# Which engine turns two query tiles, and where two query projections stand: slots 5 and 9 of an attention and feed-forward kernel

## The chip, the cores and the metric

One core of a Trainium2 chip runs the whole program. The metric is the device time of one execution in microseconds (us), and the kernel before takes 865.94 us, the median of 3 runs (865.91 to 866.72). The engines are TensorE (PE, with its weight loads as PEld), VectorE (DVE), ScalarE (ACT), GpSimd (POOL) and SyncE (SP), which issues the transfers. They run at the same time and meet only at semaphores.

## The reference

```
x = x + layernorm(attention(layernorm(x)))          # x: 4 x 1024 x 256, f32
x = x + layernorm(feed_forward(layernorm(x)))

attention: 16 query heads and 4 key/value heads of 128 (q, k) and 16 (v)
  q, k = rope(x @ wq), rope(x @ wk);  v = x @ wv
  scores = q @ k.T / sqrt(128), allowed where 0 <= i - j < 64, or j < 32 and j <= i - 64
  out = softmax(scores) @ v @ wo
feed_forward: w_up, w_down are 4-bit weights times a scale for each 64, plus a low-rank product
  relu(x @ w_up + b_up + x @ a_up @ b_up) @ w_down + b_down + ...
```

The rope turns pairs of values: out_r = xr * cos - xi * sin, out_i = xr * sin + xi * cos.

## The kernel before

**Chunks and slots.** The 4096 rows are worked in 8 chunks of 512. A chunk has 16 slots; slot n computes one set of scores (four groups of four slots: slots 0 to 3 are key group 0, 4 to 7 group 1, 8 to 11 group 2, 12 to 15 group 3). TensorE does in slot n the scores of set n, the transposes of the probabilities of set n-2, the product with the values of set n-3, and then the jobs that the table `JOBS` lists for that slot (lines 56 to 73). A job is marked NOW (this chunk), NEXT (preparing the next chunk), LAST (the feed-forward and output part of the chunk before) or OLD. All five engines walk the same table in the same order, each in its own program, without overtaking in itself.

**Kinds of jobs.** `rope` projects one query or key tile (six matmuls of 128x512: three passes over two halves of the rows). `ot` transposes the attention output, `wo` is the output projection, `xa` transposes the normalised result, `up` and `down` are the two feed-forward layers, `xn` transposes the next chunk's input. A job's result lies in one of four PSUM banks, `ring`, used in turn; TensorE waits in `claim` until the job four places before has been taken out of its bank.

**A tile's turning.** For a `rope` job ScalarE copies the bank with its halves swapped into `turned` (lines 797 and 798: "the swap"); it may do so only once the tile two before has been turned, since `turned` has two buffers. VectorE multiplies the bank by the cosines into `qrot` or `kall` (line 1019), GpSimd multiplies `turned` by the sines (line 1159), and one of the two adds both (`rotate`: line 1028 on VectorE, line 1202 on GpSimd). The list `ON_POOL` says for which tiles GpSimd does the addition. GpSimd does it at the start of the next slot. VectorE does it in `flush`, in the next slot behind the maxima of that slot's scores, `prob_low` and `sum_parts`. Scores of set 8 (the start of slot 8) wait for the turning of tile ("q", 2, 3), the fourth query tile of the third group.

**Layer norms.** For `wo`, VectorE computes mean and variance from the bank (lines 945 to 955), GpSimd the reciprocal root and the shift (lines 1184, 1188), ScalarE applies them (line 839), and GpSimd adds the residual (line 1177). VectorE then takes the statistics of that sum, half 0 at the end of slot 6 and half 1 in slot 7 behind `flush`; GpSimd needs both for its powers of slots 6 and 7; ScalarE normalises at the end of slot 7, and `xa` of slot 8 transposes it.

**Feed-forward.** For each `up` job ScalarE applies bias and relu (line 823), VectorE rounds it to the high part (line 1051, `x_h`), GpSimd subtracts to the low part (line 1164, `x_l`).

**Names in the rows.** In VectorE's program `nmax` is the maximum of a set (line 900), `p_l` the low part of the probabilities (904), `osum` (915) and `oall` (936) the attention output. In ScalarE's, `prob` is the exponential (772) and `p_h` the high part (779).

Of the kernel before, what the change touches and what calls it, by code (L numbers as in the profile page):

```python
# [48 lines left out]
def rope(*tile):  # L49
    return ("rope", tile)  # L50
# [5 lines left out]
NOW, NEXT, LAST, OLD, SETUP = 0, 1, -1, -2, "setup"  # L56
# [3 lines left out]
    2: [(OLD, ("down", 3)), (NOW, rope("q", 1, 3))],  # L60
    3: [(NOW, rope("q", 2, 0)), (NOW, rope("k", 2))],
    4: [(LAST, ("ot", 0)), (LAST, ("ot", 1)), (NOW, rope("q", 2, 1))],
    5: [(LAST, ("wo", 0)), (LAST, ("wo", 1)), (NOW, rope("q", 2, 2))],
    6: [(NOW, rope("q", 2, 3))],
    7: [(NOW, rope("q", 3, 0)), (NOW, rope("k", 3))],
    8: [(NOW, rope("q", 3, 1)), (LAST, ("xa", 0)), (LAST, ("xa", 1))],
    9: [(LAST, ("up", 0)), (LAST, ("up", 1)), (NOW, rope("q", 3, 2))],
    10: [(LAST, ("up", 2)), (LAST, ("up", 3)), (NOW, rope("q", 3, 3)), (NEXT, ("xn", 0))],
    11: [(NEXT, ("xn", 1)), (LAST, ("down", 0)), (NEXT, rope("q", 0, 0))],
    12: [(LAST, ("down", 1)), (NEXT, rope("q", 0, 1)), (NEXT, rope("k", 0))],  # L70
# [13 lines left out]


ON_POOL = [ROPE_AT[tile] for tile in [
    ("q", 1, 3), ("q", 2, 0), ("q", 2, 1), ("q", 2, 2), ("q", 2, 3), ("q", 3, 0), ("q", 3, 1),
    ("q", 3, 2), ("q", 3, 3)]]


# [1220 lines left out]
```

## Time and profile before

| | |
|---|---|
| runs, median (range) | 865.94 us (865.91 to 866.72) |
| profiled execution, own time | 867.13 us |
| its span, first to last instruction | 865.3 us |
| mean granted TensorE clock | 0.954 |
| PE busy | 750.1 us, 87% |
| DVE busy | 600.8 us, 69% |
| ACT busy | 553.5 us, 64% |
| POOL busy | 467.1 us, 54% |
| chain that ended last | PE 52%, ACT 18%, DVE 14%, issue 9%, POOL 3% |

A busy share is an average over the whole span. What one edit is worth is read where TensorE stands idle, in a timeline of one chunk, from what ended the idle time. The slot starts in TensorE's timeline are the rows of lines 539 and 533, the first of a set of scores. The rows below are of the chunk whose slot 5 starts at 355.17 us.

### The profile page before, as it was taken

The numbers are of one execution on the slowest core, as the hardware profiler recorded it, in microseconds if no ns is written. First come the engines' busy times: TensorE is split into PE (matmuls) and PEld (weight loads), VectorE is DVE, ScalarE is ACT, GpSimd is POOL, SyncE is SP. The second block draws the span as 40 slices with busy tenths as digits, with TensorE's granted clock in tenths as the row PEclk, the third lists the DMA queues.
The fourth block names the chain that finished last, engine by engine and source line by source line (L and its number), as shares of the span: only waits on it lengthen the run. The fifth ranks groups of instructions, "written<-read, shape, count | busy, mean of one in ns | idle before, by whom it ended". The sixth has DMA issues, their size and how long they took to land.

```text
span 865.3 us, 17857 instructions
## 1 busy us (share of the span) xinstructions
PE 750.1 (87%) x5922; PEld 660.6 (76%) x5922; DVE 600.8 (69%) x1289; ACT 553.5 (64%) x1274; POOL 467.1 (54%) x443
## 2 busy tenths in 40 slices
PE   4668779879997999979997999989998999799566
PEld 3456668769886989769786889778886989689456
DVE  5467457875787768776687768876787676875444
ACT  4455547675866866776767776776767676684232
POOL 2344423675657745775567654774667554774121
PEclk9879989999999999999999999999999999999678
DMA  6241201300232112200232122200341113100100
GB/s 210 54 119 27 69 27 29 78 14 1 58 76 51 22 48 46 63 14 1 64 77 47 22 49 58 50 14 1 66 106 18 16 25 69 38 14 14 48 1 25
DMA packets 133517, 39.63 MB, mean 46 GB/s; under 512 B 117392, under 2 KB 131616, under 8 KB 133424
## 3 DMA queue, kind: packets, MB, share of 16 engines
q1 hardware_dynamic: 133424, 38.44, 19.9%
q8 instruction: 52, 0.85, 0.4%
q14 instruction: 41, 0.34, 0.1%
HBM read 15.11 MB, written 4.19 MB: 22 GB/s over the span
## 4 chain that ended last, share of the span: by engine, by line
PE 52%; ACT 18%; DVE 14%; issue 9%; POOL 3%; DMA 2%; SPq 2%; ACTq 0%; DVEq 0%; POOLq 0%
PE ring L580 37%; PE ps_s L543 7%; ACT turned L798 5%; ACT prob L772 4%; ACT turned L797 3%; PE ps_t L553 3%; ACT scratch L839 3%; DVE nmax L900 3%; DVE qrot L1019 2%; DVE st L945 2%; DVE p_l L904 1%; POOL rstd L1184 1%; DMA xa<-in_L_attn_x 1%; ACT p_h L779 1%; PE ps_v L569 1%
## 5 line engine op out<-in xcount | busy, mean ns | idle before, releaser
L1159 POOL TENSOR_TENSOR turned<-turned,cs 128x512 f32<-128x512 f32 x160 | 205.5, 1292 | 169.3 <-ACT turned L798 169.0
L772 ACT ACTIVATE prob<-ps_s,nmax 128x128 f32<-128x128 f32 x512 | 146.3, 370 | 104.3 <-DVE nmax L900 104.0
L1019 DVE TENSOR_TENSOR qrot<-ring,cs 128x512 f32<-128x512 f32 x128 | 88.3, 690 | 100.0 <-ACT turned L798 99.1
L797 ACT ACTIVATE turned<-ring 64x512 f32<-64x512 f32 x160 | 95.2, 595 | 88.6 <-PE ring L580 85.4
L543 PE MATMUL ps_s<-kall,qrot 128*128 128x128 f32 x1024 | 144.7, 285 | 0.0
L543 PEld LDWEIGHTS ps_s<-kall,qrot 128*128 128x128 f32 x1024 | 128.9, 196 | 0.5
L580 PE MATMUL ring<-xt_h,wq_h 128*128 128x512 f32 x256 | 110.5, 431 | 5.7 <-DVE xt_l L1039 4.0
L1184 POOL TENSOR_TENSOR rstd<-vareps,minus_half 128x2 f32<-128x2 f32 (+1 forms) x56 | 42.2, 753 | 122.5 <-DVE vareps L955 122.4
L1164 POOL TENSOR_TENSOR x_l<-scratch,x_h 128x512 fp32r<-128x512 f32 x56 | 71.9, 1285 | 60.0 <-DVE x_h L1051 60.0
L580 PE MATMUL ring<-xt_l,wq_h 128*128 128x512 f32 x256 | 103.8, 405 | 0.0
L580 PE MATMUL ring<-xt_h,wq_l 128*128 128x512 f32 x256 | 103.4, 404 | 0.0
L1202 POOL TENSOR_TENSOR qrot<-qrot,turned 128x512 f32<-128x512 f32 x72 | 93.6, 1300 | 12.2 <-issue 9.1
L904 DVE SCALAR_TENSOR_TENSOR p_l<-ps_t,p_h 128x512 f16<-128x512 f32 x128 | 87.4, 683 | 13.6 <-ACT p_h L779 13.5
L779 ACT ACTIVATE p_h<-ps_t 128x512 f16<-128x512 f32 x128 | 76.3, 596 | 32.0 <-PE ps_t L553 29.6
L553 PE MATMUL ps_t<-id,prob 128*128 128x128 f32 x512 | 80.5, 281 | 18.5 <-DVE p_l L904 17.2
L798 ACT ACTIVATE turned<-ring 64x512 f32<-64x512 f32 x160 | 94.4, 590 | 1.9
L900 DVE TENSOR_REDUCE nmax<-ps_s 128x4 f32<-128x512 f32 x128 | 87.2, 681 | 6.9 <-PE ps_s L543 4.2
L580 PE MATMUL ring<-ot_h,wup_h 128*128 128x256 f32 x256 | 76.8, 300 | 8.2 <-DVE ot_l L1039 8.2
L553 PEld LDWEIGHTS ps_t<-id,prob 128*128 128x128 f32 x512 | 62.1, 146 | 19.5 <-issue 19.5
L580 PE MATMUL ring<-wdn_h,x_h 128*128 128x256 f32 x256 | 74.6, 292 | 0.2 <-POOL x_l L1164 0.2
L580 PE MATMUL ring<-ot_l,wup_h 128*128 128x256 f32 x256 | 73.8, 288 | 0.0
L580 PE MATMUL ring<-ot_h,wup_l 128*128 128x256 f32 x256 | 73.8, 288 | 0.0
(113 smaller groups left out, 1739.6 us busy)
## 6 DMA issues: line engine op xcount, KB each, us to landing
kall<-kall SPq DMA_DIRECT2D x160, 64.0 KB, 2.3
vwin<-vnat SPq DMA_DIRECT2D x144, 38.2 KB, 1.9
xa<-in_L_attn_x SPq DMA_DIRECT2D x8, 512.0 KB, 4.3
scratch<-in_L_attn_x SPq DMA_DIRECT2D x16, 256.0 KB, 2.9
out<-scratch SPq DMA_DIRECT2D x16, 256.0 KB, 2.1
scratch<-in_L_attn_wq SPq DMA_DIRECT2D x4, 512.0 KB, 4.6
oall<-oall SPq DMA_DIRECT2D x14, 128.0 KB, 2.4
cs<-in_tables SPq DMA_DIRECT2D x2, 512.0 KB, 6.9
```

The lines of the kernel that those rows point to most:

```text
L543: mm = pe.matmul(to[:, k, :], qrot[:, g % 2, blk, :, :].rearrange("p r q -> p (r q)"), keys(g, s, k), start=False, stop=True, skip_group_c ...
L553: e = pe.transpose(ps_t[:, k * P:(k + 1) * P], prob[:, m % 2, k, :], id32[:, :])
L580: mm = pe.matmul(to, a[pa], b[pb], start=first and i == 0 and j == 0, stop=last and i == len(terms) - 1 and j == len(PASSES) - 1)
L772: e = nc.scalar.activation(prob[:, n % 2, k, :], ps_s[n % 2][:, k, :], ACT.Exp, bias=nmax[:, n % 2, k:k + 1])
L779: nc.scalar.activation(p_hl[0][:, m % 2, :], ps_t[:, :], ACT.Copy, scale=PSCALE).then_inc(ph_done, 1)
L797: nc.scalar.activation(turned[0:64, n % 2, :], ps[64:128, :], ACT.Copy)
L798: nc.scalar.activation(turned[64:128, n % 2, :], ps[0:64, :], ACT.Copy).then_inc(swapped, 1)
L900: V.tensor_reduce(nmax[:, n % 2, :], ps_s[n % 2][:, :, :], AX_X, ALU.max, negate=True).then_inc(max_done, 1)
L904: V.scalar_tensor_tensor(p_hl[1][:, m % 2, :], ps_t[:, :], PSCALE, p_hl[0][:, m % 2, :], ALU.mult, ALU.subtract).then_inc(pl_done, 1)
L1019: V.tensor_tensor(rotated(n), in_blocks(tile, ring[bank][:, :]), in_blocks(tile, cs[:, (half + label) % 2, 0, :]), ALU.mult).then_inc(take ...
L1159: G.tensor_tensor(turned[:, n % 2, :], turned[:, n % 2, :], cs[:, (half + label) % 2, 1, :], ALU.mult).then_inc(sin_done, 1)
L1202: G.tensor_tensor(rotated(n), rotated(n), in_blocks(ROPE_ORDER[n], turned[:, n % 2, :]), ALU.add).then_inc(rot_done, 1)
```

## The change

Two things are changed. In slots 5 and 9 of the table the query projection stands ahead of the two `wo` jobs and ahead of the two `up` jobs. And the third and the fourth query tile of the third group, ("q", 2, 2) and ("q", 2, 3), leave `ON_POOL`, so that VectorE does their addition.

```
-    5: [(LAST, ("wo", 0)), (LAST, ("wo", 1)), (NOW, rope("q", 2, 2))],
+    5: [(NOW, rope("q", 2, 2)), (LAST, ("wo", 0)), (LAST, ("wo", 1))],
...
-    9: [(LAST, ("up", 0)), (LAST, ("up", 1)), (NOW, rope("q", 3, 2))],
+    9: [(NOW, rope("q", 3, 2)), (LAST, ("up", 0)), (LAST, ("up", 1))],
...
 ON_POOL = [ROPE_AT[tile] for tile in [
-    ("q", 1, 3), ("q", 2, 0), ("q", 2, 1), ("q", 2, 2), ("q", 2, 3), ("q", 3, 0), ("q", 3, 1),
+    ("q", 1, 3), ("q", 2, 0), ("q", 2, 1), ("q", 3, 0), ("q", 3, 1),
     ("q", 3, 2), ("q", 3, 3)]]
```

VectorE, slots 5 and 6 of a chunk, before. Line 1019 is the cosine product of a query tile, 945 to 955 the statistics, with `ring` for those of `wo` and `scratch` for those of the residual sum.

```order
L915 TENSOR_REDUCE osum<-ps_v 128x68
L945 BN_STATS st<-ring 128x6 x2
L949 BN_AGGR mv<-st 128x2 x2
L953 TENSOR_SCALAR minus_mean<-mv 128x2
L955 TENSOR_SCALAR vareps<-mv 128x2
L945 BN_STATS st<-ring 128x6 x2
L949 BN_AGGR mv<-st 128x2 x2
L953 TENSOR_SCALAR minus_mean<-mv 128x2
L955 TENSOR_SCALAR vareps<-mv 128x2
L1019 TENSOR_TENSOR qrot<-ring,cs 128x16x32
L900 TENSOR_REDUCE nmax<-ps_s 128x4
```

The same place after the change:

```order
L915 TENSOR_REDUCE osum<-ps_v 128x68
L1019 TENSOR_TENSOR qrot<-ring,cs 128x16x32
L945 BN_STATS st<-ring 128x6 x2
L949 BN_AGGR mv<-st 128x2 x2
L953 TENSOR_SCALAR minus_mean<-mv 128x2
L955 TENSOR_SCALAR vareps<-mv 128x2
L945 BN_STATS st<-ring 128x6 x2
L949 BN_AGGR mv<-st 128x2 x2
L953 TENSOR_SCALAR minus_mean<-mv 128x2
L955 TENSOR_SCALAR vareps<-mv 128x2
L900 TENSOR_REDUCE nmax<-ps_s 128x4
```

The cosine product of ("q", 2, 2) now stands ahead of both sets of statistics.

VectorE, from the end of slot 6 into slot 7 after the change. Both rows of line 1028 are new; the rest stood in the same order before.

```order
L936 TENSOR_TENSOR oall<-osum,rsum 128x8x2x16
L1028 TENSOR_TENSOR qrot<-qrot,turned 128x16x32
L1019 TENSOR_TENSOR qrot<-ring,cs 128x16x32
L945 BN_STATS st<-scratch 128x6 x2
L949 BN_AGGR mv<-st 128x2 x2
L953 TENSOR_SCALAR minus_mean<-mv 128x2
L955 TENSOR_SCALAR vareps<-mv 128x2
L900 TENSOR_REDUCE nmax<-ps_s 128x4
L904 SCALAR_TENSOR_TENSOR p_l<-ps_t,p_h 128x512
L915 TENSOR_REDUCE osum<-ps_v 128x68
L1028 TENSOR_TENSOR qrot<-qrot,turned 128x16x32
L945 BN_STATS st<-scratch 128x6 x2
```

The first new row stands ahead of the statistics of half 0, the second ahead of those of half 1. On GpSimd the same two additions are gone, one ahead of its power of slot 6, one ahead of that of slot 7.

ScalarE, slot 9, the difference. Line 823 is the relu of the two `up` jobs, 797 and 798 the swap of ("q", 3, 2):

```order
 L772 ACTIVATE prob<-ps_s,nmax 128x128 x4
-L823 ACTIVATE scratch<-ring,bup 128x256 x4
-L797 ACTIVATE turned<-ring 64x512
-L798 ACTIVATE turned<-ring 64x512
+L797 ACTIVATE turned<-ring 64x512
+L798 ACTIVATE turned<-ring 64x512
+L823 ACTIVATE scratch<-ring,bup 128x256 x4
 L779 ACTIVATE p_h<-ps_t 128x512
```

The swap has moved ahead of the relus; VectorE's cosine product ahead of its two casts and GpSimd's sine product ahead of its two subtractions follow it in the same way. SyncE's program is the same in both.

## Rows read from the trace of the kernel before

**Rows 1.** Timeline of TensorE: start us, us, what, count, [idle before <- releaser].
```profile
358.57 0.39 PE L580 MATMUL ring<-wo_h,ot_h 128*128 128x256 f32 x1 [1.54 <-DVE ot_l L1039]
...
361.52 0.40 PE L580 MATMUL ring<-xt_h,wq_h 128*128 128x512 f32 x1
...
362.93 0.28 PE L539 MATMUL ps_s<-mband,id 128*128 128x128 bf16 x2
...
367.88 0.63 PE L553 MATMUL ps_t<-id,prob 128*128 128x128 f32 x4 [0.52 <-DVE p_l L904]
...
374.47 0.28 PE L539 MATMUL ps_s<-mband,id 128*128 128x128 bf16 x2 [2.89 <-POOL qrot L1202]
...
382.50 0.39 PE L580 MATMUL ring<-ot_h,wup_h 128*128 128x256 f32 x1 [1.72 <-DVE ot_l L1039]
...
386.84 0.29 PE L539 MATMUL ps_s<-mband,id 128*128 128x128 bf16 x2
...
398.70 0.50 PE L580 MATMUL ring<-xt_h,wq_h 128*128 128x512 f32 x1 [0.18 <-DVE xt_l L1039]
```

**Rows 2.** Timeline of TensorE, start of slot 8 in the second and last chunk.
```profile
182.45 0.27 PE L539 MATMUL ps_s<-mband,id 128*128 128x128 bf16 x2 [2.87 <-issue]
...
757.48 0.27 PE L539 MATMUL ps_s<-mband,id 128*128 128x128 bf16 x2 [2.87 <-issue]
```

**Rows 3.** Timeline of ScalarE, slots 5 to 9.
```profile
359.88 1.14 ACT L772 ACTIVATE prob<-ps_s,nmax 128x128 f32<-128x128 f32 x4 [0.73 <-DVE nmax L900]
363.22 1.02 ACT L839 ACTIVATE scratch<-ring,nmr,rstd 128x256 f32<-128x256 f32 x2 [2.20 <-POOL nmr L1188]
364.27 0.60 ACT L797 ACTIVATE turned<-ring 64x512 f32<-64x512 f32 x1
...
366.41 0.59 ACT L779 ACTIVATE p_h<-ps_t 128x512 f16<-128x512 f32 x1
...
379.91 0.59 ACT L797 ACTIVATE turned<-ring 64x512 f32<-64x512 f32 x1
...
384.69 1.79 ACT L823 ACTIVATE scratch<-ring,bup 128x256 f32<-128x256 f32 x4
```

**Rows 4.** Timeline of VectorE, slots 5 to 11.
```profile
360.64 0.75 DVE L945 BATCH_NORM_STATS2 st<-ring 128x6 f32<-128x256 f32 x2
...
363.24 0.16 DVE L955 TENSOR_SCALAR vareps<-mv 128x2 f32<-128x2 f32 x1
365.50 0.69 DVE L1019 TENSOR_TENSOR qrot<-ring,cs 128x512 f32<-128x512 f32 x1 [2.10 <-ACT turned L798]
...
368.33 1.24 DVE L936 TENSOR_TENSOR oall<-osum,rsum 128x256 f32<-128x256 f32 x1
...
371.26 0.73 DVE L953 TENSOR_SCALAR minus_mean<-mv 128x2 f32<-128x2 f32 x1
...
371.98 0.68 DVE L900 TENSOR_REDUCE nmax<-ps_s 128x4 f32<-128x512 f32 x1
...
385.58 0.43 DVE L1051 CAST x_h<-scratch 128x512 fp32r<-128x512 f32 x1 [1.07 <-ACT scratch L823]
386.52 1.14 DVE L1051 CAST x_h<-scratch 128x512 fp32r<-128x512 f32 x1 [0.51 <-ACT scratch L823]
...
395.57 0.68 DVE L900 TENSOR_REDUCE nmax<-ps_s 128x4 f32<-128x512 f32 x1
```

**Rows 5.** Groups by line: VectorE's additions; busy us, mean ns of one, idle before.
```profile
L1028 DVE TENSOR_TENSOR qrot<-qrot,turned 128x512 f32<-128x512 f32 x56 | 40.5, 723 | 1.9 <-POOL turned L1159 1.9
```

**Rows 6.** Timeline of GpSimd, slots 5 to 9.
```profile
362.14 0.71 POOL L1184 TENSOR_TENSOR rstd<-vareps,minus_half 128x2 f32<-128x2 f32 x1 [0.88 <-DVE vareps L955]
...
378.35 1.27 POOL L1202 TENSOR_TENSOR qrot<-qrot,turned 128x512 f32<-128x512 f32 x1
...
386.09 1.29 POOL L1164 TENSOR_TENSOR x_l<-scratch,x_h 128x512 fp32r<-128x512 f32 x1 [2.29 <-DVE x_h L1051]
```

**Rows 7.** Stretch of slot 8, chunk of 279 us: PE, PEld, DVE, ACT, POOL busy, PEclk, DMA.
```profile
280.00:284.00 4.00, 4.00 (x24) 3.51 (x23) 2.18 (x4) 3.96 (x9) 3.92 (x5) 0.57 0.00 0
```

## The prediction, as it stood before the changed kernel ran

> **What bounds the kernel now.** I read the page first: TensorE is busy 87% of the span and holds 52% of the chain that ended last, so the question is where it stands idle. The timeline of TensorE in the chunk whose slot 5 starts at 355.17 us answers it [rows 1]: 1.54 us in slot 5, where the first `wo` matmul waits for VectorE's `ot_l`; 0.52 in slot 7 for `p_l`; 2.89 at the start of slot 8, for GpSimd's turning of the fourth query tile; 1.72 in slot 9, where `up` waits for `ot_l`; 0.18 in slot 11 for `xt_l`. The wait at slot 8 stands in all seven chunks after the first, from 2.87 us in the second chunk to 2.87 in the last [rows 2]. The change aims at slots 5, 8 and 9. Between slot 12 and slot 4 TensorE does not wait, so what a chunk wins or loses by slot 12 it keeps. Then I read the timelines of the three other engines for slots 5 to 11, to see who is late once a wait is gone.
>
> **Slot 5, TensorE.** The six matmuls of ("q", 2, 2) last 1.41 us (361.52 to 362.93, rows 1). Put first, they fill the wait for `ot_l`: `wo` still starts at 358.57, and slot 6 starts at 361.47 instead of 362.93, a gain of 1.4.
>
> **Slot 5, the others.** ScalarE's swap of that tile can only follow the exponential of 359.88, which ends at 361.02 [rows 3]; the swap takes 1.2 (two copies of 0.60) and ends at 362.24. VectorE, ready at 360.64 for the `wo` statistics, now has the cosine product in front of them and waits until 362.28. The two sets of statistics took 2.76 (360.64 to 363.40) and were followed by 2.10 of idle time before the cosine product [rows 4]; now they end at 365.64. GpSimd's power and shift take 0.99, from 0.08 behind the statistics, as in [rows 6] and the norm that follows at 363.22. So ScalarE's second `wo` norm starts at 366.80 and `p_h` of slot 6 at 367.71, where it stood at 366.41 [rows 3]: 1.3 late. TensorE's transposes in slot 7 wait for the `p_l` behind it: 369.09 instead of 367.88. The 1.4 won has become 1.2 lost.
>
> **Slots 6 to 8, the moved additions.** Seven chunks times two additions leave GpSimd; VectorE's take 0.72 each [rows 5], 0.60 start to start beside a neighbour. VectorE has `p_l` at 368.34 (1.3 late). It gets two things back. `oall` took 1.24 and `minus_mean` 0.73, both drawn out by a GpSimd operation in flight; free, `oall` takes 0.42 and `minus_mean` 0.17. I take both as free, since GpSimd's residual ends at 369.18 and its sine product at 371.92, 0.45 before each of them; that returns 0.8 and 0.56. Then 1.3 - 0.8 + 0.6 (addition) - 0.56 = 0.55: the maxima of set 7 start at 372.53, not 371.98 [rows 4]. Behind them `p_l`, `osum` (0.60, 0.60, 0.28) and the second addition, 374.01 to 374.70. Slot 8 starts at about 374.8, against 374.47: the wait for GpSimd has only been exchanged for one for VectorE, 0.3 later. The statistics of half 1 start 1.16 late (374.61 for 373.45), GpSimd's power waits for them in front of two sine products and the addition of ("q", 3, 0), which so ends at 380.78, not 379.62 [rows 6]. ScalarE's next swap needs that addition: 380.87 for 379.91 [rows 3]. `up` follows at 383.44, not 382.50 [rows 1]: 0.94 late.
>
> **Slot 9, TensorE.** ("q", 3, 2) fills 1.4 of the wait. `up` lasts 2.95, so slot 10 starts at 386.39, not 386.84: 0.45 gained.
>
> **Slots 9 to 11, the others.** Everything now hangs on the end of the swap of ("q", 3, 2), T = 386.99 (exponential 384.63, swap 385.79). GpSimd's sine product runs from T + 0.08 to T + 1.37. The four relus follow the swap (1.79, [rows 3]), so the first cast is ready at T + 0.92, inside it. In before the second cast (386.52) met GpSimd's 386.09 to 387.38, took 1.14 instead of 0.43, and ended 0.28 behind it [rows 4, 6]. By that, the first cast ends at T + 1.65, GpSimd's `x_l` starts at T + 1.73, and the second cast, ready at T + 1.86, is caught as well and ends at T + 3.3. Before, a swap, and 0.6 of waiting, stood between these casts and the next maxima; now the maxima follow at once, at 390.20. From there: exponential 390.92, relus 391.94 to 393.73; VectorE's `p_l`, `osum` and `rsum`, then `oall` caught by GpSimd's addition to 393.18, one cast free, one caught to 395.16, cosine product 395.08, `xt_l`, and the maxima of set 11 at 396.32, against 395.57 [rows 4]. So `xt_l` of slot 11 and the first projection of the next chunk come 0.75 late: 399.45, not 398.70 [rows 1]. Net for the chunk: +0.75, with TensorE waiting some 1.4 in slot 11, where it now waits 0.18.
>
> A row shows that a VectorE operation between two SBUF operands is stretched while GpSimd works [rows 4, 6]. The Trainium skill (GPSIMD Engine Reference, 1. Specifications) states which: those in a 2-port mode or with two SBUF inputs. The latter are also the moved additions; so by that rule the two of them are newly exposed, and each that meets GpSimd loses what the cast lost, while by my reading they fall where GpSimd is idle. This case's mean of 723 ns against 0.69 for the cosine product leaves room for some.
>
> **The sum.** Six chunks (second to seventh) at +0.75 are +4.5. The last has no `xn` in slots 10 and 11, so it keeps its -0.45. The first has no LAST jobs; there only the two additions move, beside weight preparation during which VectorE is idle for more than a microsecond per slot: 0. Sum +4.05. The profiled execution takes 867.13 us (span 865.3 and 1.8 around it), so 871.2 for it; it lies 1.2 above the median of the runs, 865.94, which becomes 870.0.
>
> Bounds of what the trace does not show. A cast is not caught, or is: 0.43 or 1.14. Clock: a wait of 2.9 in before was followed in other chunks by matmuls at a granted 0.57, near the lower of two levels (1.2 of 2.4 GHz) [rows 7]. That stretch of 4 us cost 4 x 0.43 = 1.7. The new wait in slot 7 is 3.3 long; a loss of 1.7 behind it fits into the 2 us of idle time left ahead of slot 8. I take 0; the other end is 0.3 a chunk.
>
> **Rivals.**
> - *The second cast escapes.* The margin is 0.13 us, and the rest of the chain is known to about 0.1. Then the maxima of slot 10 start at 389.2, ScalarE is back in step with TensorE by the swap of slot 10, and each chunk keeps 0.45: 7 x 0.45 = 3.2, 862.8 us. For it: a small margin. Against it: both casts hang on the same swap, so a shift upstream does not widen it.
> - *The covers hold.* The later statistics are absorbed and each chunk keeps the 1.4 of slot 5: 7 x 1.4 = 9.9, 856.1 us. For it: the 1.54 and 1.72 are true idle time of TensorE. Against it: TensorE already waits for `p_l` in slot 7 (0.52), so nothing is spare there.
> - *The additions meet GpSimd.* Slower: one new addition per chunk is caught, at the price of a caught cast, 1.14 - 0.43 = 0.71, from the point at which GpSimd's sine product of slot 6 starts before VectorE's addition (margin 0.6). 6 x 0.71 = 4.3 more: 874.3 us.
> - *Gains and losses cancel*, or the change does nothing: with the swap of 380.87 bound by ScalarE alone (0.4 earlier) the chunk loses 0.35, and with the last chunk's gain and a freer slot 5 in the second this comes near 866.5.
>
> **Chances.** Forecast (both casts caught) 0.50, escape 0.20, covers hold 0.10, additions caught 0.10, cancel 0.10. The noise of this measurement is about 0.2%, 1.7 us: faster by more 0.30, within 0.12, slower 0.58. The range that leaves out the covers' case and the far end of the caught additions is 862 to 873.5; the forecast's own is 868 to 872.
>
> **What would show it.** Right: TensorE's wait in slot 5 under 0.4; a wait of about 3.3 for `p_l` in slot 7; slot 8 released by VectorE's line 1028; VectorE idle about 1.6 ahead of the cosine product in slot 5; two casts of 0.7 and 1.4 in slot 9; a wait of over 1 us for `xt_l` in slot 11. A chunk (slot 5 to slot 5) 0.7 longer. Wrong: no long wait in slot 7, which would say that the statistics do not lie on the path; or a wait for `xt_l` still near 0.2, which would speak for one of the two faster rivals, told apart by the casts of slot 9.

## The result: 0.4% faster, where 0.5% slower was forecast

The changed kernel takes 863.74 us (median of 20 runs, 861.66 to 866.32) beside 866.62 us for the kernel before on the same chip (median of 20, 864.64 to 872.16). The ratio is 0.9963 with an interval of 0.9949 to 0.9978, some 3.2 us less (the two medians lie 2.9 apart). The forecast was 870.0 against 865.94, a ratio of 1.0047. The time lies inside the range given (862 to 873.5), but on the side that had a chance of 0.30, and it is the time of the first rival, "the second cast escapes" (862.8). The experiments below confirm that rival's mechanism, and end with three kernels at 0.980 to 0.983.

The page of the changed kernel, its parts 1 (busy time and share of the span) and 4 (the chain that ended last):

```profile
span 861.1 us, 17853 instructions
PE 753.0 (87%) x5922; PEld 659.9 (77%) x5922; DVE 598.2 (69%) x1305; ACT 551.8 (64%) x1274; POOL 448.7 (52%) x427
...
PE 50%; DVE 18%; ACT 14%; issue 9%; POOL 4%; DMA 2%; SPq 1%; ACTq 0%; DVEq 0%; POOLq 0%
```

GpSimd lost 16 additions, two in each of the eight chunks, and 18 us of busy time (467.1 to 448.7). VectorE took them over and is nevertheless 2.6 us less busy, mainly because operations that GpSimd used to draw out now run free (`oall` lasts 530 ns in the mean instead of 755, `minus_mean` 169 instead of 251). VectorE's part of the last chain rose from 14% to 18%. This execution took 862.91 us for a span of 861.1; that of before took 867.13 for 865.3.

TensorE's timeline after, the chunk that [rows 1] shows of before, and from the chunk ahead of it the start of slot 8 (start, duration, engine, line, operation, tiles, then in brackets the idle time and what ended it). To lay it beside [rows 1], add 3.31, the difference between the two starts of slot 5 (355.17 and 351.86):

```profile
276.85 0.39 PE L533 MATMUL ps_s<-mfull,id 128*128 128x512 bf16 x1 [0.37 <-DVE qrot L1028]
...
365.82 1.09 PE L553 MATMUL ps_t<-id,prob 128*128 128x128 f32 x4 [3.20 <-DVE p_l L904]
...
380.10 0.39 PE L580 MATMUL ring<-ot_h,wup_h 128*128 128x256 f32 x1 [0.64 <-DVE ot_l L1039]
...
394.86 0.50 PE L580 MATMUL ring<-xt_h,wq_h 128*128 128x512 f32 x1 [0.16 <-DVE xt_l L1039]
```

The wait of 1.54 in slot 5 is gone. The waits of 0.52, 2.89 and 1.72 in slots 7, 8 and 9 have become 3.20 in slot 7, 0.37 at slot 8 (none in the chunk shown, for a reason told below) and 0.64 in slot 9. The wait in slot 11 has not grown: 0.16, where 1.4 was forecast. From slot 5 to slot 10 this chunk took 31.67 us before (355.17 to 386.84) and takes 31.19 now (351.86 to 383.05).

VectorE's timeline of the same chunk, for slots 5 to 9, which answers to [rows 4]:

```profile
358.94 0.69 DVE L1019 TENSOR_TENSOR qrot<-ring,cs 128x512 f32<-128x512 f32 x1 [1.55 <-ACT turned L798]
359.55 0.75 DVE L945 BATCH_NORM_STATS2 st<-ring 128x6 f32<-128x256 f32 x2
...
362.14 0.16 DVE L955 TENSOR_SCALAR vareps<-mv 128x2 f32<-128x2 f32 x1
...
366.27 0.42 DVE L936 TENSOR_TENSOR oall<-osum,rsum 128x256 f32<-128x256 f32 x1
366.62 0.69 DVE L1028 TENSOR_TENSOR qrot<-qrot,turned 128x512 f32<-128x512 f32 x1
...
369.01 0.17 DVE L953 TENSOR_SCALAR minus_mean<-mv 128x2 f32<-128x2 f32 x1
...
370.64 0.68 DVE L1028 TENSOR_TENSOR qrot<-qrot,turned 128x512 f32<-128x512 f32 x1
...
384.53 1.16 DVE L1051 CAST x_h<-scratch 128x512 fp32r<-128x512 f32 x2 [0.17 <-ACT scratch L823]
385.60 0.68 DVE L900 TENSOR_REDUCE nmax<-ps_s 128x4 f32<-128x512 f32 x1
```

In these rows the cosine product waits 1.55 ahead of the statistics; the two additions (366.62 and 370.64) last their undisturbed 0.69 and 0.68, `oall` 0.42 and `minus_mean` 0.17 instead of 1.24 and 0.73; and in slot 9 the two casts together last 1.16. The maxima follow at 385.60. Those last two rows are where the forecast and the run part.

**Where the 4.2 us of span went.** The starts of the slots in the two executions lie apart by an amount that changes like this:

| place | before minus after | change |
|---|---|---|
| second chunk, slot 5 | 163.81 - 163.06 = 0.75 | +0.75 (start-up and first chunk) |
| third chunk, slot 5 | 259.94 - 257.14 = 2.80 | +2.05 |
| fourth, slot 5 | 355.17 - 351.86 = 3.31 | +0.51 |
| fifth, slot 5 | 452.70 - 449.73 = 2.97 | -0.34 |
| sixth, slot 5 | 547.94 - 544.43 = 3.51 | +0.54 |
| seventh, slot 5 | 643.15 - 639.13 = 4.02 | +0.51 |
| last, slot 5 | 738.23 - 733.69 = 4.54 | +0.52 |
| last, slot 14 | 793.10 - 789.10 = 4.00 | -0.54 |

An undisturbed chunk gives 0.51 to 0.54. The last 0.2 of the 4.2 come behind slot 14. Two entries stand out. In the second chunk of before `up` ran at a lower clock (below). Between slot 5 of the fourth chunk and slot 5 of the fifth, TensorE has two waits of 1.19 and 1.68, at and in slot 0 of the fifth, which were 0.89 and 1.12 before; they stand there in every kernel of this study with somewhat other lengths, and their cause was not looked for. The last chunk gives back 1.03 at slot 12. So what the change is worth by its own mechanism is six times 0.5, less 0.5 in the last chunk: 2.5 us; the rest of the 4.2 is what differs between two executions.

### The profile page after: what moved, and what is told of

The parts are those of the page before. It is cut to its first block, busy times and chain, and to the rows that moved or that the text cites. A ratio compares the mean times of both kernels' runs of the same rounds, so it can differ in the third digit from the quotient of the medians.

```text
span 861.1 us, 17853 instructions
## 1 busy us (share of the span) xinstructions
PE 753.0 (87%) x5922; PEld 659.9 (77%) x5922; DVE 598.2 (69%) x1305; ACT 551.8 (64%) x1274; POOL 448.7 (52%) x427
## 4 chain that ended last, share of the span: by engine, by line
PE 50%; DVE 18%; ACT 14%; issue 9%; POOL 4%; DMA 2%; SPq 1%; ACTq 0%; DVEq 0%; POOLq 0%
PE ring L580 35%; PE ps_s L543 7%; ACT turned L798 4%; ACT prob L772 4%; DVE st L945 3%; PE ps_t L553 3%; ACT turned L797 3%; DVE nmax L900 3%; DVE qrot L1019 2%; POOL rstd L1184 2%; DVE p_l L904 1%; ACT scratch L839 1%; DVE qrot L1028 1%; POOL turned L1159 1%; DVE mv L949 1%
## 5 line engine op out<-in xcount | busy, mean ns | idle before, releaser
L543 PE MATMUL ps_s<-kall,qrot 128*128 128x128 f32 x1024 | 142.0, 282 | 0.0
L543 PEld LDWEIGHTS ps_s<-kall,qrot 128*128 128x128 f32 x1024 | 126.7, 193 | 0.5
L580 PE MATMUL ring<-xt_h,wq_h 128*128 128x512 f32 x256 | 112.5, 439 | 5.8 <-DVE xt_l L1039 3.9
L1202 POOL TENSOR_TENSOR qrot<-qrot,turned 128x512 f32<-128x512 f32 x56 | 72.9, 1302 | 9.6 <-issue 7.1
```

Of the source, the lines that this page charges most:

```text
L543: mm = pe.matmul(to[:, k, :], qrot[:, g % 2, blk, :, :].rearrange("p r q -> p (r q)"), keys(g, s, k), start=False, stop=True, skip_group_c ...
L580: mm = pe.matmul(to, a[pa], b[pb], start=first and i == 0 and j == 0, stop=last and i == len(terms) - 1 and j == len(PASSES) - 1)
```

## The experiments

Each kernel below was timed against the kernel before on the same chip.

**Only slot 9 reordered** (slot 5 and `ON_POOL` as before).

```
-    9: [(LAST, ("up", 0)), (LAST, ("up", 1)), (NOW, rope("q", 3, 2))],
+    9: [(NOW, rope("q", 3, 2)), (LAST, ("up", 0)), (LAST, ("up", 1))],
```

> Only the order of slot 9 is changed; slot 5 and the additions stay as before. Theory (the projection covers TensorE's wait ahead of up, and the two casts escape GpSimd because the relus, back to back, take 1.57 us): up still starts where it did (1.72 us behind the values), slot 10 starts 1.39 us earlier in each of seven chunks, the last gives about 1 us back at slot 12 for GpSimd's addition; 6 x 1.39 + 0.4 = 8.7 us, ratio about 0.990. Rival (the gain of the whole change comes from the wait at slot 8, for which slot 9 is nothing): ratio 0.998 to 1.000. Second rival (the casts are caught here): the wait for xt_l in slot 11 is over 1 us and the ratio is 0.997 or above.

Measured: 860.06 us, ratio 0.9925 (0.9905 to 0.9945). The wait ahead of `up` is gone, yet slot 8 to slot 10 takes 11.66 (371.24 to 382.90) against 12.37 before, 0.7 less and not the 1.4 that the projection lasts. The missing 0.7 is in slot 8. Windows of slot 8 in this kernel, and then in before (stretch, its length, busy time of each engine, granted clock, DMA):

```profile
371.24:376.87 5.63, 5.63 (x37) 5.03 (x38) 3.54 (x10) 5.54 (x13) 4.60 (x5) 0.70 0.02 4
```

```profile
279.35:285.02 5.67, 5.67 (x36) 5.05 (x37) 3.58 (x10) 5.58 (x13) 4.61 (x5) 0.70 0.00 0
374.47:378.93 4.46, 4.28 (x37) 3.71 (x37) 2.36 (x8) 4.40 (x9) 3.92 (x5) 1.00 0.02 6
```

In these rows slot 8 lasts 4.46 at a granted clock of 1.00 and 5.63 or 5.67 at 0.70, each time behind a wait of TensorE of 2.9. Before, the 1.2 lost were swallowed by the wait for `up`, which was 1.72 in the chunk with the fast slot 8 and only 0.52 in the one with the slow slot 8:

```profile
287.39 0.39 PE L580 MATMUL ring<-ot_h,wup_h 128*128 128x256 f32 x1 [0.52 <-DVE ot_l L1039]
```

So slots 8 and 9 together took 12.37 to 12.41 in six of the seven chunks (13.93 in the second, told of in the last section); once that wait is covered the loss shows. The expected 0.990 had left this out. Slot 9's order alone is worth twice the whole change.

**Both slots reordered, all additions left on GpSimd.**

> Both slots are reordered, the two additions stay on GpSimd. Theory (the additions on VectorE only exchange one wait for another): slot 8 starts about where it does with the whole change or 0.3 us later, GpSimd's power of slot 7 is free 0.5 us earlier, up starts 0 to 0.35 us earlier; ratio to before 0.994 to 0.997. Rival (the moved additions carry the gain): ratio 1.000 or above, with the 2.9 us wait for GpSimd still ahead of slot 8.

Measured: 860.66 us, 0.9931 (0.9911 to 0.9951). Slot 7 waits 3.20 for `p_l`, slot 8 another 0.67 for GpSimd's addition; slot 5 to slot 10 takes 30.85. That is slightly below the 0.994 expected. Slot 5's order adds nothing to slot 9's (0.9925).

**Only the two additions moved.**

```
-    ("q", 1, 3), ("q", 2, 0), ("q", 2, 1), ("q", 2, 2), ("q", 2, 3), ("q", 3, 0), ("q", 3, 1),
+    ("q", 1, 3), ("q", 2, 0), ("q", 2, 1), ("q", 3, 0), ("q", 3, 1),
```

> Only the two additions move to VectorE, both slots keep their order. Theory: they lengthen VectorE's row ahead of the maxima of set 7 and of the statistics of half 1, up starts 0.9 to 1.2 us later in each chunk, nothing covers it: 7 x 0.9 to 1.2 = 6 to 8 us, ratio 1.007 to 1.010; VectorE's addition in slot 6 is caught by GpSimd's sine product. Rival (slot 8's wait for GpSimd was the bound): faster, ratio 0.99 to 0.997.

Measured: 877.69 us, 1.0121 (1.0100 to 1.0143), the slowest of all. VectorE's timeline of slots 6 and 7:

```profile
369.68 1.25 DVE L936 TENSOR_TENSOR oall<-osum,rsum 128x256 f32<-128x256 f32 x1
370.85 1.78 DVE L1028 TENSOR_TENSOR qrot<-qrot,turned 128x512 f32<-128x512 f32 x1
```

GpSimd's and TensorE's rows of the same kernel at that place:

```profile
370.69 1.39 POOL L1159 TENSOR_TENSOR turned<-turned,cs 128x512 f32<-128x512 f32 x1
```

```profile
376.75 0.39 PE L539 MATMUL ps_s<-mband,id 128*128 128x128 bf16 x2 [3.82 <-DVE qrot L1028]
```

The addition, 0.68 when free, lasts 1.78 beside GpSimd's sine product, and slot 8 waits 3.82 instead of 2.89. The Trainium skill (GPSIMD Engine Reference, 1. Specifications) says that GpSimd contends with VectorE's instructions that have two SBUF inputs; this trace agrees, with 1.10 us lost. This is the mechanism of the rival "the additions meet GpSimd". In the changed kernel it does not occur. There `oall` and GpSimd's next sine product both come 1.27 later, counted from slot 5; `oall` so falls behind GpSimd's residual and is free, and the addition (366.62 in the rows above, 14.76 behind slot 5 against 14.31 here) starts 0.66 ahead of the sine product (367.28), where here it starts 0.16 behind it.

The time lies above the range expected (1.007 to 1.010). From slot 5 to slot 10 a chunk loses 1.6 (33.27, 356.54 to 389.81, against 31.67) and not 0.9 to 1.2: ahead of the statistics of half 1 VectorE loses 1.70 to the caught addition and 0.60 to the free one and gets 0.56 back from `minus_mean`. The caught addition had been foreseen but not priced.

**The second cast made late.** The changed kernel with one tiny copy (128x8) on ScalarE between the two pairs of relus of slot 9.

```
+                    if n == 1 and half is not None:
+                        nc.scalar.activation(idle[:, :], bup[:, :], ACT.Copy)
```

> The changed kernel, with one tiny ScalarE copy (128x8) ahead of the second up job's relus, so that VectorE's second cast of slot 9 is ready some 0.2 us later. Theory (what failed in the prediction is only that the relus last 1.57 us and not 1.79, so that the second cast gets in ahead of GpSimd's subtraction by about 0.1 us): the cast is now caught, ends about 1 us later, the maxima of slot 10 follow, and the wait for xt_l in slot 11 grows from 0.16 to 1 us or more; some 0.8 to 1.2 us a chunk in six chunks, 5 to 7 us slower than the changed kernel, ratio to before about 1.003. Rival (the cast has nothing to do with it, slots 10 and 11 have slack): ratio to before as with the whole change, 0.996 to 0.997.

Measured: 867.27 us, 1.0008 (0.9996 to 1.0021): 0.0045, or 3.9 us, above the changed kernel, for a copy of 0.21 which moved the second pair of relus by 0.1. VectorE's timeline in slot 9 of the second chunk (this kernel's lines stand up to three further down):

```profile
193.99 0.69 DVE L1022 TENSOR_TENSOR qrot<-ring,cs 128x512 f32<-128x512 f32 x1 [1.56 <-ACT turned L799]
194.85 2.38 DVE L1054 CAST x_h<-scratch 128x512 fp32r<-128x512 f32 x2 [0.17 <-ACT scratch L826]
197.15 0.68 DVE L903 TENSOR_REDUCE nmax<-ps_s 128x4 f32<-128x512 f32 x1
```

And TensorE in slot 11 of the third chunk and of the fourth:

```profile
301.77 0.50 PE L581 MATMUL ring<-xt_h,wq_h 128*128 128x512 f32 x1 [1.00 <-DVE xt_l L1042]
...
396.49 0.50 PE L581 MATMUL ring<-xt_h,wq_h 128*128 128x512 f32 x1 [0.29 <-DVE xt_l L1042]
```

The two casts last 2.38 instead of 1.16 (a window that cuts the pair gives the second 1.55, from 195.68); the maxima start 3.19 behind the end of the swap (193.96). The forecast had 3.21 for that (386.99 to 390.20). TensorE then waits 1.00 to 1.05 for `xt_l` in three of the six chunks, and 0.30 or less in the others, where the cast still escaped. Those others show that the copy itself is not the cause: from slot 5 of the sixth chunk to slot 5 of the seventh, with the cast free, this kernel takes 94.84 and the changed kernel 94.70; in the third chunk, with the cast caught, 95.60 and 94.72. So the forecast's mechanism exists, and it lies 0.1 us away from the changed kernel. From slot 11 to slot 13 a chunk in which it strikes takes 15.18 (295.58 to 310.76) against 14.33: 0.85 more, where the forecast had 1.2.

**Only slot 5 reordered.**

> Only slot 5 is reordered, nothing else is changed. Theory: the cover over the wait at wo is given back in slot 7, because VectorE takes the cosine product of (q,2,2) ahead of the wo statistics, and up cannot start before GpSimd's chain in slot 8 lets it. In the kernel with both slots reordered slot 5 to slot 8 lasts 19.88 against 19.41 and 19.30 before, so slot 8 is 0.5 later; from slot 8 on up is late by as much: about 0.5 us lost per chunk in seven chunks, ratio 1.003 to 1.005. Rival: the 1.4 us taken from the wait at wo stay in the end, 7 times 1.4 = 10 us, ratio 0.989. Second rival: it cancels out in the up wait of before (1.72), ratio 1.000.

Measured: 870.02 us, 1.0028 (1.0013 to 1.0044). Slower, as expected, and just under the range given (1.003 to 1.005). Slot 5 to slot 8 takes 19.91 (548.72 to 568.63), where it took 19.31 (547.94 to 567.25), and slots 8 and 9 stay at 12.36. The 1.4 that the projection covers at `wo` is given back in slot 7, with 0.6 on top.

**Which addition costs: only that of ("q", 2, 3) on VectorE**, both slots reordered.

> Both slots reordered as in the changed kernel, but only the addition of the fourth query tile of the third group, (q,2,3), goes to VectorE; that of (q,2,2) stays on GpSimd. Theory: what the two additions cost beside the reordering alone (ratio 0.9963 against 0.9931) comes from the second of them. In the traces of the two kernels slot 5 starts at 351.81 and 351.86, the wo statistics of slot 6 and the transposes of slot 7 stand at the same times, and the first difference is VectorE's addition of 0.60 ahead of the second job's statistics in slot 7: vareps 371.90 against 372.48, rstd 372.14 against 372.72, the pair of sine products 373.07 against 373.64, (q,3,0)'s addition on GpSimd 375.55 against 376.15, the low parts for up 378.95 against 379.35, slot 10 at 382.66 against 383.05. Then this kernel measures as the changed one: 0.996 (0.995 to 0.998), slot 5 to slot 10 31.2 to 31.3. Rival: the first addition (366.62 on VectorE) is what costs; then it measures as the reordering alone, 0.993, and slot 5 to slot 10 is 30.85.

Measured: 865.13 us, 0.9970 (0.9960 to 0.9981), as the changed kernel; slot 5 to slot 10 31.25 (543.38 to 574.63). The first addition is free, for it lies where GpSimd's own and a drawn-out `oall` lay; the second stands 0.6 ahead of the statistics on which GpSimd's power, two sine products, an addition, ScalarE's swap and `up` all hang.

**The statistics first.** Both slots reordered for TensorE and ScalarE; VectorE and GpSimd do the two `wo` jobs of slot 5 ahead of the cosine and the sine product of ("q", 2, 2). First with all additions on GpSimd, then with both on VectorE as in the changed kernel.

```
-                    items(c, slots[n], half, seq)
+                    items(c, sorted(slots[n], key=lambda plan: n == 5 and plan[0][1][0] == "rope"), half, seq)
```
(the same key in GpSimd's loop over the slot's jobs)

> Both slots reordered, all additions on GpSimd as before, but in slot 5 VectorE and GpSimd do the statistics and the powers of the two wo jobs first and the cosine and sine products of (q,2,2) last; TensorE and ScalarE keep the projection first. Theory: the slot's loss comes from VectorE's 1.55 of waiting for the cosine product ahead of the statistics (358.94 in the changed kernel); without it the low probabilities of slot 6 come about 1 us earlier, the transposes' wait in slot 7 falls from 3.20 to 1.0 to 2.2, slot 8 starts about 1 to 2 earlier than in the reordering alone, and if its clock stays at 1.00 the ratio is 0.985 to 0.989; if the clock falls to 0.7 in slot 8, 0.989 to 0.992. Rival: GpSimd becomes the bound (its late sine product and addition of (q,2,2) push the rest), the wait moves to slot 8 at the rotated queries, and the ratio is 0.993 or more.

Measured: 851.54 us, 0.9829 (0.9812 to 0.9846), 15 to 16 us less than before, and beyond the 0.985 to 0.989 of the theory. TensorE's timeline, slots 7 and 8:

```profile
360.85 0.63 PE L553 MATMUL ps_t<-id,prob 128*128 128x128 f32 x4 [0.94 <-DVE p_l L904]
...
367.22 0.28 PE L539 MATMUL ps_s<-mband,id 128*128 128x128 bf16 x2 [2.67 <-POOL qrot L1202]
```

VectorE's in slot 5 of the same kernel:

```profile
354.56 0.75 DVE L945 BATCH_NORM_STATS2 st<-ring 128x6 f32<-128x256 f32 x2
...
357.16 0.16 DVE L955 TENSOR_SCALAR vareps<-mv 128x2 f32<-128x2 f32 x1
357.26 0.69 DVE L1019 TENSOR_TENSOR qrot<-ring,cs 128x512 f32<-128x512 f32 x1
```

The 1.55 ahead of the cosine product is gone, since ScalarE's copies are ready by the time VectorE is through with the statistics. The wait in slot 7 falls from 3.20 to 0.94, and now slot 5's cover counts. GpSimd's addition becomes the bound at slot 8, 2.67, as the rival said, but early enough: slot 5 to slot 8 takes 18.12 (349.10 to 367.22) where the kernel with both slots reordered takes 19.88.

> The changed kernel, with the statistics of the wo jobs ahead of the cosine and sine products of (q,2,2) on VectorE and GpSimd in slot 5, the additions of (q,2,2) and (q,2,3) on VectorE. Theory: as the run beside it, but with the additions' delay of 0.4 us per chunk left in: 0.003 above that run, 0.988 to 0.992. Rival: with GpSimd now the bound in slots 5 to 8, the additions on VectorE take 2.6 us from it per chunk and this kernel is the faster of the two, 0.985 or below.

Measured: 853.11 us, 0.9854 (0.9831 to 0.9877). It is not shown to be the faster of the two, and lies 0.0025 above, near the theory's 0.003 (the time itself is below its range of 0.988 to 0.992): slot 8 then waits 2.52 for VectorE's addition in place of 2.67 for GpSimd's, and `up` 0.64.

**Three attempts at the new bound.** With the statistics first: only ("q", 2, 2)'s addition on VectorE; GpSimd's addition of ("q", 2, 3) ahead of its power in slot 7; and both together.

```
                    if n == 7 and body != FIRST:
+                       power_x1(c, 0)
                        power_x1(c, 1)
...
-                   if n == 6 and body != FIRST:
-                       power_x1(c, 0)
```

> The order with the statistics first (ratio 0.9829), with only the addition of (q,2,2) on VectorE, that of (q,2,3) on GpSimd. In that order's trace GpSimd works without a break from 358.33 to 364.73 (two sine products, the residual, the addition of (q,2,2) of 1.47), then powers, then adds (q,2,3), which ends at 367.10 and releases slot 8 at 367.22; oall 1.03 and minus_mean 0.71 on VectorE are drawn out beside it. Theory: without the 1.47 on GpSimd oall lasts 0.42 and minus_mean 0.17, VectorE's vareps comes some 0.5 earlier, and slot 8 starts 0.5 to 0.7 earlier; ratio 0.978 to 0.981. Rival: the addition of 0.60 on VectorE eats what it frees, as in the changed kernel, and the ratio stays at 0.983 or goes to 0.986.

> The order with the statistics first, all additions on GpSimd, and in slot 7 GpSimd adds (q,2,3) before it powers the first statistics of x1, where it had the power (0.71) and the wait for VectorE's vareps (364.90) in front. Theory: GpSimd's addition sets slot 8 (wait 2.67, released by it); it can start at 364.7 instead of 365.84, so slot 8 starts about 1.0 to 1.1 earlier, and the powers, 1.2 later, still come before ScalarE's norms at 369.06; ratio 0.974 to 0.978. Rival: the later power delays the norms and the sine product of (q,3,0), the time returns as a wait at up in slot 9, ratio 0.983. A clock of 0.7 in slot 8 would take 1.2 of it.

> Both of the above together: the addition of (q,2,3) ahead of the powers on GpSimd, that of (q,2,2) on VectorE. Theory: GpSimd's sine product of (q,2,3) can start at 362.2 instead of 363.44, its addition then ends near 365.0, and slot 8 is bound by about that: 2 us earlier than with the statistics first alone, if nothing else comes in between; ratio 0.968 to 0.974. Rival: VectorE's maxima of set 7 (364.74) become the bound of what follows in slots 8 and 9, and up waits for the low parts; ratio as for the addition ahead of the powers alone, 0.975 to 0.980.

Measured: 850.45 us, 0.9813 (0.9799 to 0.9826); 849.43 us, 0.9804 (0.9785 to 0.9822); 856.03 us, 0.9868 (0.9853 to 0.9883). The first is not told apart from the kernel with the statistics first alone: the spans are 848.3 and 848.2, and slot 6 to slot 8 takes 11.77 (355.30 to 367.07) against 11.74. The second has the lowest median of all, with an interval that overlaps those two. Its TensorE timeline in slot 8:

```profile
365.39 0.28 PE L539 MATMUL ps_s<-mband,id 128*128 128x128 bf16 x2 [1.65 <-POOL qrot L1202]
369.41 0.66 PE L636 MATMUL ring<-id,scratch 128*128 128x128 f32 x4 [0.66 <-ACT scratch L839]
370.39 0.66 PE L636 MATMUL ring<-id,scratch 128*128 128x128 f32 x4 [0.33 <-ACT scratch L839]
```

The wait at slot 8 fell by 1.0, as expected, and 1.0 came back at the end of the same slot, where the transposes of the normalised sum now wait 0.66 and 0.33 for ScalarE: its rival, at another place than the one it named. From slot 8 to slot 9 it takes 5.50 where the kernel with the statistics first takes 4.46 (fifth chunk). Its span is 2.5 shorter than that kernel's (845.7 against 848.2). Of this 0.84 was there by slot 6 of the fourth chunk (354.64 against 355.48), 1.06 at slot 15 of the last (782.35 against 783.41), and 1.4 come behind it, so from the fourth chunk on the edit gains about nothing, and a gain by it is not shown. The third fell short of both its theory and its rival. VectorE in slots 6 and 7 of that kernel:

```profile
363.68 1.04 DVE L936 TENSOR_TENSOR oall<-osum,rsum 128x256 f32<-128x256 f32 x1
364.65 0.68 DVE L1028 TENSOR_TENSOR qrot<-qrot,turned 128x512 f32<-128x512 f32 x1
...
367.83 0.68 DVE L900 TENSOR_REDUCE nmax<-ps_s 128x4 f32<-128x512 f32 x1
```

And GpSimd's sine product at the same place:

```profile
364.68 1.80 POOL L1159 TENSOR_TENSOR turned<-turned,cs 128x512 f32<-128x512 f32 x1 [0.24 <-ACT turned L798]
```

`oall` is drawn out all the same, now by the residual (361.94 to 364.44 on GpSimd); the addition comes on top, and as it starts 0.03 ahead of GpSimd's sine product it is that product which is drawn out, to 1.80; and the maxima of set 7 start 9.95 behind the start of slot 6 (357.88), against 9.30 in the kernel before it. ScalarE's exponential, its swaps and its norms follow, and the transposes wait 1.72.

## Why the prediction was wrong

**Slots 5 to 9 came out as written.** With 3.31 added, the fourth chunk reads: slot 6 at 361.51 (forecast 361.47); end of the statistics 365.61 (365.64); transposes of slot 7 at 369.13 (369.09); maxima of set 7 at 372.47 (372.53); `up` at 383.41 (383.44); slot 10 at 386.36 (386.39). The chunk had gained 0.48, forecast 0.45. The releasers are those named too: `p_l` in slot 7 with 3.20, VectorE's line 1028 at slot 8. Only slot 8 itself began later in this chunk, at 375.28 (forecast 374.8), because of the clock (last section).

**The step that failed** is in "Slots 9 to 11, the others": "The four relus follow the swap (1.79, [rows 3])". The 1.79 was taken for their duration. ScalarE's timeline after:

```profile
383.05 0.59 ACT L798 ACTIVATE turned<-ring 64x512 f32<-64x512 f32 x1
383.66 1.57 ACT L823 ACTIVATE scratch<-ring,bup 128x256 f32<-128x256 f32 x4
```

Back to back the four last 1.57. The 1.79 held 0.2 of waiting between the two pairs, since TensorE's second `up` ended (385.61) only after the first pair of relus was done; the row groups the four and does not show it. Cut by a window, the same timeline of before has the second pair of slot 9, and then the second pair of slot 10, where the wait is long enough to be listed:

```profile
385.65 0.84 ACT L823 ACTIVATE scratch<-ring,bup 128x256 f32<-128x256 f32 x2
...
391.72 0.84 ACT L823 ACTIVATE scratch<-ring,bup 128x256 f32<-128x256 f32 x2 [0.26 <-PE ring L580]
```

The second pair of slot 9 starts 0.96 behind the first (384.69). In the changed kernel both `up` jobs are finished by the time ScalarE comes from the swap, so no wait can be in it. 0.22 less puts the second cast ready 1.64 behind the swap, not 1.86, while GpSimd's `x_l` starts 1.72 behind it (forecast 1.73):

```profile
383.71 1.28 POOL L1159 TENSOR_TENSOR turned<-turned,cs 128x512 f32<-128x512 f32 x1 [2.29 <-ACT turned L798]
385.36 2.71 POOL L1164 TENSOR_TENSOR x_l<-scratch,x_h 128x512 fp32r<-128x512 f32 x2 [0.36 <-DVE x_h L1051]
```

The margin of 0.13 on the one side was one of 0.1 on the other. The two casts took 1.16 together. The first, caught by the sine product, ends near 385.28 (0.28 behind the 384.99 of that product, the distance in [rows 4, 6], and just ahead of `x_l`); that leaves 0.43 for the second, its free duration, though GpSimd's `x_l` begins while it runs. The maxima start at 385.60, 1.3 earlier than forecast, and the chunk keeps its gain. The prediction had named this sign itself: a wait for `xt_l` still near 0.2, with the casts of slot 9 to tell which rival it was. That is 6 x (0.75 + 0.5) = 7.5 us; less the 1.0 by which the last chunk fell short (below) it is 6.5 of the 7.3 between the forecast (ratio 1.0047) and the result (0.9963).

**Its price was also too high.** Where the cast is caught a chunk loses 0.85, not 1.2, by the run with the late relu. With the gain of 0.5 that leaves 0.35 a chunk, or 2 us in six. The forecast would have been slower by 0.2% and not 0.5% even if its step had held.

**The last chunk did not keep its 0.45.** TensorE and GpSimd of the changed kernel:

```profile
776.99 0.27 PE L539 MATMUL ps_s<-mband,id 128*128 128x128 bf16 x2 [1.26 <-issue]
```

```profile
775.63 1.25 POOL L1202 TENSOR_TENSOR qrot<-qrot,turned 128x512 f32<-128x512 f32 x1
```

Set 12 waits for the addition of ("q", 3, 3), which ends at 776.88. Measured from slot 11 the addition starts 4.71 in (770.92 to 775.63), where it started 3.66 in before (775.95 to 779.61), behind two `x_l` that hang on the later relus; the wait of 0.24 before became 1.26. In the other chunks TensorE has a projection and a transpose more in slot 11, so nothing shows. The forecast took the last chunk as one with less to wait for; it is one with less cover. So the rival's 3.2 us and the 3.2 measured agree in part by luck: it sums seven chunks at 0.45, and the traces show six at 0.5 and one at -0.5.

**Two smaller slips.** Sixteen additions moved, in eight chunks and not seven. And "between slot 12 and slot 4 TensorE does not wait" does not hold at slot 0 of the fifth chunk, where it waited 0.89 and 1.12 before; in the two executions profiled this took 0.86 of the gain.

**Slot 5's cover and the additions were read rightly.** "The 1.4 won has become 1.2 lost" is borne out by the run with slot 5 alone (1.0028), and the 0.6 of an addition ahead of the statistics by that with one addition (0.9970 against 0.9931). What the forecast did not ask is whether slot 5's loss was needed: it came from the place of one product in VectorE's order, and the kernel with the statistics first has slot 5's cover without it.

**The sign was decided by a margin of 0.13 us** with an error in it of 0.22, and the forecast gave it odds of 0.50 to 0.20. With the chain known to about 0.1, as it says itself, the two were nearly even.

## What to carry over

Before a duration is used as a term, look whether its row groups several instructions, and whether the stretch contains a wait that the change takes away. When a step's outcome turns on a margin no larger than the error of the chain, forecast the two outcomes as even. And when a job is moved forward to cover a wait of TensorE, ask for each other engine whether it has to follow, and leave it at the order that releases the next stage. In slot 5 TensorE and ScalarE took the projection first and VectorE and GpSimd kept their order: that turned 0.9931 into 0.9829 with the additions on GpSimd, and 0.9963 into 0.9854 with them on VectorE.

## What the runs showed of the hardware

**A VectorE operation met by GpSimd.** Free and caught: cast 0.43 and 1.55, `oall` 0.42 and 1.25, `minus_mean` 0.17 and 0.73, addition 0.68 and 1.78. The same instruction is free in one kernel and caught in another, by what GpSimd does at that moment, and 0.1 us decides it. In these meetings the one that starts second pays most. The addition that starts 0.16 behind GpSimd's sine product (370.85 and 370.69) lasts 1.78 and the product 1.39; the one that starts 0.03 ahead of it (364.65 and 364.68, the last kernel) lasts 0.68 and the product 1.80 instead of 1.28, and 1.80 to 1.82 in all seven chunks. So the engines do not meet only at semaphores. Not every operation is exposed: the cosine product, which reads a PSUM bank, lasts 0.68 or 0.69 all 160 times, before and after, also where GpSimd starts beside it (367.28 in the changed kernel):

```profile
367.23 0.69 DVE L1019 TENSOR_TENSOR qrot<-ring,cs 128x512 f32<-128x512 f32 x1
```

**The granted clock behind waits.** The windows of before at `up` and the projection of slot 9, in the second and the fourth chunk:

```profile
190.51:196.38 5.87, 5.87 (x31) 5.42 (x31) 2.77 (x6) 2.92 (x9) 2.57 (x2) 0.71 0.24 35
382.50:386.84 4.34, 4.34 (x30) 3.89 (x31) 2.76 (x6) 2.92 (x9) 2.02 (x2) 1.00 0.29 44
```

The same matmuls take 1.53 us more at 0.71. Both stretches come behind the same two waits, of 2.9 at slot 8 and 1.72 at `up`, and only one of them is slow. In the changed kernel, where `up` has waited 0.64, the clock is 1.00 in both chunks and `up` lasts 2.95; that is 1.5 of the 2.05 which the second chunk gained. It is seen in one profiled execution, so it is not counted as a gain of the change. After the 3.20 in slot 7 of the changed kernel the clock fell as well; its windows from the transposes of slot 7 to slot 8 and over slot 8, in the fourth chunk, and the former in the third:

```profile
271.23:276.85 5.62, 5.25 (x24) 3.94 (x25) 5.37 (x16) 3.48 (x9) 2.22 (x4) 0.70 0.00 0
...
365.82:371.97 6.15, 6.14 (x24) 4.85 (x25) 5.90 (x17) 3.99 (x10) 2.24 (x4) 0.53 0.01 1
371.97:376.12 4.15, 4.15 (x38) 3.71 (x38) 2.45 (x9) 4.09 (x9) 3.32 (x4) 1.00 0.02 4
```

At 0.70 the idle time ahead of slot 8 still absorbs it (0.37 left). At 0.53, near the lower of the two levels (1.2 of 2.4 GHz), TensorE is busy throughout and slot 8 starts 0.5 later. Slot 8 then takes 4.15 where it took 4.66 in the third chunk, which waited 0.32 for ScalarE in its transposes, and slot 9 is within 0.1 of where it would have been. The forecast had priced this at 0 with 1.7 fitting into 2 us of idle time.
